# Two cross-attention layers and two feed-forward layers on one core: the sums of the first attention's key chunks change engines

## The chip, the cores and the metric

The kernel runs on 1 core of one Trainium2 chip. The time is the device time of one execution in microseconds (us); several executions are taken and their median is quoted. The engines are TensorE (PE; its weight loads are shown as PEld), VectorE (DVE), ScalarE (ACT), GpSimd (POOL) and SyncE (SP), which issues DMAs. They run side by side and meet only at semaphores.

## The reference

`x` holds 2048 tokens of 256 features, the context 1601 tokens of 192. Each of two layers adds a cross attention and then a feed-forward network to `x`. Only the first cross attention is touched by the change; what matters of it is

```python
q_in = x @ Wq + _lora(x, q_down, q_up, q_alpha)
org_ctx = context[:, :end, :]                      # 1597 tokens
k_in = org_ctx @ Wk + _lora(org_ctx, k_down, k_up, k_alpha)
v_in = org_ctx @ Wv + _lora(org_ctx, v_down, v_up, v_alpha)
out = _attention(q_in, k_in, v_in)                 # 16 heads of 64, softmax over the keys
...
s = jnp.einsum('bhid,bhjd->bhij', q, k) * SCALE
p = jax.nn.softmax(s, axis=-1)
o = jnp.einsum('bhij,bhjd->bhid', p, v)
```

So for every head and query, 1597 exponentials have to be summed, and the product with the values is divided by that sum.

## The kernel before

The prologue makes queries, keys and values; then `attention` runs as "a0" (the first attention, `hp=2`, `ring=5`), the first feed-forward network follows, then `attention` again as "a1" (`hp=4`), and the last networks. `own_sum` is true for a0 alone: there the sums of exponentials are made by adds on VectorE and GpSimd.

**Blocks.** a0 goes through 8 groups of two heads and 4 blocks of 512 queries each: N = 32 blocks. The keys lie in KCH = 13 chunks of 128, so that NS = 13 steps make a block. The last chunk, number 12 (`merged`), has 61 keys, and its two heads share one tile of scores: head 0 in rows 0 to 60, head 1 in rows 64 to 124.

**PE** runs an order fixed when the kernel is built (`whole_block` under `@block.tensor`). In step st it makes the scores of chunk st (L1002; L993 for the merged chunk), the product of the probabilities of chunk st - 2 with the values (L1015), and, between them, the *items* of the next block. An item is a *look* (L963: a rough pass of scores, 400 keys for 128 queries, of which only the largest is wanted), a *turn* (L972: the row maxima turned into a row, two in a block), or the *spread* (L1023: the sums of the block before, summed over partitions). There are 32 looks in a block; the spread stands between looks 7 and 8, turn 0 behind look 18, and turn 1 at the very end, at the start of step 12. Items take three PSUM banks in rotation, so that an item waits until the item three places earlier has been read:

```python
was = None if final else last_on(bank, k, first)
```

The scores of the next block's chunk 0 wait for turn 1's row (`shifted`) and for the exponentials of chunk 12.

**ScalarE** makes the exponentials of each chunk (L1150; L1148 for the merged one) into `probs`, a ring of 5 chunks, and copies the rows of the turns (L1132). A slot of the ring is free once the values product and the add of its old chunk are done.

**VectorE** (`whole_block` under `@block.vector`) reduces each look to its maxima (L1083) and, after looks 15 and 31, these to the shifts on which the turns wait (L1087). In between, at fixed look numbers, stand other works: `join` after look 3 (L1094: sums of both engines of the block before added together), `invert` after look 20 (L849), and the adds.

**The adds** (`add_chunk`, L822 for whole chunks of 128x1024, L820 for one head's half of the merged chunk, 61x512). Adder a = 0 is GpSimd, a = 1 VectorE. Adder a sums the chunks a, a + 2, a + 4, ...; its first add takes two chunks from `probs`. GpSimd so adds chunk 2 to chunk 0, then 4, 6, 8 and 10, and both halves of chunk 12: `ADDS` = 7. VectorE adds chunk 3 to chunk 1, then 5, 7, 9 and 11: `ADDS` = 5. Each add waits for the exponentials of its newest chunk, the first also for the spread of the block before. Between its fifth and sixth add GpSimd multiplies the output of the block before by the reciprocal sums (`apply`, L865). VectorE's adds stand behind a look:

```python
if own_sum and adds < ADDS[1] and k >= UNITS * (1 + ADDERS * (adds + 1) + 1) // (NS - 1):
    add_chunk(dve, nc.vector, 1, adds, n)
```

with `UNITS` = 32 looks and `NS - 1` = 12, and what is left of them behind look 31. In the last block there are no looks.

Of the kernel before, what the change touches and what calls it, by code (L numbers as in the profile page):

```python
# [35 lines left out]
KCH = -(-CTX // P)  # L36
# [651 lines left out]
def attention(nc, mem, sem, name, hp, groups, passes, p1_rows, shift, scale, ring, attn, copies, rows, keep, next_loads=None):  # L688
# [17 lines left out]
    own_sum = hp == 2  # L706
    keys = ORG if own_sum else CTX
    narrow = 64 if own_sum else 32
    merged = KCH - 1 if own_sum else None
    rounds = hp // 2  # L710
    NS = KCH * rounds
# [6 lines left out]
    UNITS = hp * PER_HEAD  # L718
# [5 lines left out]
    ADDERS = 2  # L724
    PACED = 2
    ADDS = [len(range(a, KCH, ADDERS)) - 1 + (a == (KCH - 1) % ADDERS) for a in range(ADDERS)]
    SCORES = 2 * NS - (merged is not None)


# [36 lines left out]

    def added(c):

        return ADDS[c % ADDERS] if c == merged else max(1, c // ADDERS)

    recip, compact, inverse = keep(f"{name}_recip", [P, BLK]), keep(f"{name}_compact", [P, hp, TPB]), keep(f"{name}_inverse", [P, hp, TPB])
    if own_sum:
# [3 lines left out]
    with ExitStack() as ctx:  # L776
# [27 lines left out]

        def add_chunk(engine, ops, a, k, n):

            c = min(a + ADDERS * (k + 1), KCH - 1)
            engine.wait_ge(probs_ready, n * NS + c + 2)
            if k == 0:

                engine.wait_ge(spread_ready, n + 1)
                first = probs[:, a % ring]
            else:
                engine.wait_ge(sums_added[a], n * ADDS[a] + ADDS[a] + k)
                first = sums[a]
            if c == merged:

                j = k - (ADDS[a] - 2)
                rows = slice(64 * j, 64 * j + rows_of(c, ORG))
                ops.tensor_tensor(sums[a][rows, j, :], sums[a][rows, j, :], probs[rows, c % ring, 0, :], ALU.add).then_inc(sums_added[a], 1)  # L820
            else:
                ops.tensor_tensor(sums[a][:], first if k == 0 else first[:], probs[:, c % ring], ALU.add).then_inc(sums_added[a], 1)  # L822
# [253 lines left out]
        @block.vector  # L1076
        def _(dve):
            def reduce_look(k, m):

                j, t, quarter = k // PER_HEAD, k // QUARTERS % TPB, k % QUARTERS  # L1080
                bank = bank_of("look", k)
                dve.wait_ge(look_ready, m * UNITS + k + 1)
                nc.vector.tensor_reduce(peaks[:, j * TPB + t, quarter:quarter + 1], ps[:, bank, 0:PIECE], AX.X,  # L1083
                                        ALU.max).then_inc(look_reduced, 1)
                if k % PER_HEAD == PER_HEAD - 1:
                    dve.wait_ge(look_reduced, m * UNITS + k + 1)
                    nc.vector.tensor_reduce(shifts[:, j * TPB:(j + 1) * TPB], peaks[:, j * TPB:(j + 1) * TPB],  # L1087
                                            AX.X, ALU.max, negate=True).then_inc(shifts_ready, 1)

            def join(n):  # L1090

                for a in range(ADDERS):
                    dve.wait_ge(sums_added[a], n * ADDS[a] + 2 * ADDS[a])
                nc.vector.tensor_tensor(sums[1][:], sums[0][:], sums[1][:], ALU.add).then_inc(sums_joined, 1)  # L1094

            def whole_block(n, last=None, final=False):
                adds = 0
                for k in range(UNITS):
                    if not final:
                        reduce_look(k, n + 1)  # L1100
                    if last is not None and k == INVERT_AT:
                        invert(dve, last)
                    if own_sum and last is not None and k == JOIN_AT:
                        join(last)
                    if own_sum and adds < ADDS[1] and k >= UNITS * (1 + ADDERS * (adds + 1) + 1) // (NS - 1):
                        add_chunk(dve, nc.vector, 1, adds, n)
                        adds += 1
                for k in range(adds, ADDS[1] if own_sum else 0):
                    add_chunk(dve, nc.vector, 1, k, n)


            dve.sem_inc(out_copied, 1)
            for k in range(UNITS):
                reduce_look(k, 0)
            if own_sum:

                dve.sem_inc(sums_added[1], ADDS[1])
                dve.sem_inc(sums_joined, 1)
            whole_block(0)
            with dve.Fori(0, N - 2) as n:  # L1120
                whole_block(n + 1, n)
            whole_block(N - 1, N - 2, final=True)
            if own_sum:
                join(N - 1)

        @block.scalar
        def _(act):
            def shift_row(j, par, b, m):

                bank = bank_of("turn", j)  # L1130
                act.wait_ge(turned, m * hp + j + 1)
                nc.scalar.copy(qst[shift:shift + 1, par, j, last_stack, bass.ds(b * BLK, BLK)],  # L1132
                               ps[shift:shift + 1, bank, :]).then_inc(shifted, 1)

            def exponentials(st, n, first=False):
                k = rows_of(st // rounds, CTX)
                act.wait_ge(scores_ready, n * SCORES + min(2 * st + 2, SCORES))

                back = 0 if st >= ring else 1
                was = st - ring if st >= ring else max(s for s in range(NS) if s % ring == st)  # L1140
                if not (first and back):
                    c = was // rounds
                    act.wait_ge(values_done, (n - back) * KCH + KCH + c + 1)
                    if own_sum:
                        a = c % ADDERS
                        act.wait_ge(sums_added[a], (n - back) * ADDS[a] + ADDS[a] + added(c))
                if st == merged:
                    nc.scalar.activation(probs[:, st % ring, 0, :], ps[:, S_BANKS + 2 * (st % 2), :], ACT.Exp, scale=scale).then_inc(probs_ready, 1)  # L1148
                else:
                    nc.scalar.activation(probs[0:k, st % ring], ps[0:k, S_BANKS + 2 * (st % 2):S_BANKS + 2 * (st % 2) + 2, :],  # L1150
                                         ACT.Exp, scale=scale).then_inc(probs_ready, 1)

            def copy_spread(n):

                act.wait_ge(spread_ready, n + 1)
                act.wait_ge(sums_out, n * 16 + 16)
                nc.scalar.copy(spread_sums[:], ps[:, bank_of("spread", 0), :]).then_inc(spread_copied, 1)

            def whole_block(par, b, next_par, next_b, n, final=False):
                for st in range(AHEAD, NS + AHEAD):  # L1160
                    for j in range(hp):
                        if turn_step[j] == st and not final:
                            shift_row(j, next_par, next_b, n + 1)
                    if st < NS:
                        exponentials(st, n)
                    elif not final:
                        exponentials(st - NS, n + 1)
                    if st == spread_step:
                        copy_spread(n)
                act.wait_ge(values_done, n * KCH + 2 * KCH)  # L1170
                if own_sum:
                    nc.scalar.copy(attn[:, bass.ds(n * BLK, BLK)], ps[:, O_BANK, :]).then_inc(out_copied, 1)
                else:

                    act.wait_ge(attn_done, n + 2)
                    nc.scalar.copy(outs[:], ps[:, O_BANK, :]).then_inc(out_copied, 1)

            for j in range(2):
                start(act, first_looks[j][1::2], looks_in[j])
            if own_sum:  # L1180
                act.wait_ge(prepared, 1)
            start(act, first_rest[1::2], stacked[0])
            start(act, group_copies(1, 1)[1::2], stacked[1])

            act.sem_inc(probs_ready, 1)
            for j in range(hp):
                shift_row(j, 0, 0, 0)
            for st in range(AHEAD):
                exponentials(st, 0, first=True)
            def two_groups(i, final=False):  # L1190
                for par in range(2):
                    g = i * 2 + par
                    with act.Fori(0, BLOCKS - 1) as b:
                        whole_block(par, b, par, b + 1, g * BLOCKS + b)
                    whole_block(par, BLOCKS - 1, 1 - par, 0, g * BLOCKS + BLOCKS - 1, final=final and par == 1)

            with act.Fori(0, groups // 2 - 1) as i:
                two_groups(i)
            two_groups(groups // 2 - 1, final=True)
            if own_sum:  # L1200
                copy_spread(N)
# [843 lines left out]
```

## Time and profile before

| | |
|---|---|
| time, median of 3 executions | 2380.38 us (2376.82 to 2381.43) |
| the profiled execution | 2379.4 us |
| its span, first to last instruction | 2377.6 us |
| busy: PE, PEld, DVE | 2182.5, 1131.2, 1715.9 us |
| busy: ACT, POOL | 1147.3, 655.9 us |
| mean granted clock of TensorE, share of full | 0.958 |

The span and the engines' busy times come from one profiled execution. Matmuls are pipelined and their ends are modelled, so PE shown as busy may still wait. A timeline row gives the start in us from the span's start, the length in us, engine, line, operation and tiles; "x5" is five in a row, which may overlap by a little, and the bracket at the end is the engine's idle time ahead of it and what ended that. The first attention lies between about 237 and 1210 us.

### The profile page before, as it was taken

How to read it: one execution, taken by the hardware profiler on the slowest of the kernel's cores; microseconds unless marked ns; L12 is line 12 of the kernel's file. 1: busy time of each engine (PE TensorE's matmuls, PEld its weight loads, DVE VectorE, ACT ScalarE, POOL GpSimd, SP SyncE). 2: the span in 40 equal slices, each digit the busy share in tenths (PEclk: the TensorE clock that was granted, in tenths of full speed). 3: DMA queues.
4: the chain of work that ended last, by engine and by line, in shares of the span. 5: the costliest groups of instructions: out<-in, count | busy, mean ns of one | idle time of the engine just before them, and what ended most of it. 6: DMA issues, size and time to landing. Idle time of an engine off the chain costs nothing. (4 is left out here: it accounts for less than half of the span.)

```text
span 2377.6 us, 50938 instructions
## 1 busy us (share of the span) xinstructions
PE 2182.5 (92%) x18996; PEld 1131.2 (48%) x18996; DVE 1715.9 (72%) x3178; ACT 1147.3 (48%) x1321; POOL 655.9 (28%) x355
## 2 busy tenths in 40 slices
PE   7898999999999999999989993999999999999927
PEld 4354444444444444455566661444444444346416
DVE  5634777777777777777725775898988989544494
ACT  1112355555555555555521220577777777822591
POOL 0001255555555555555521212000000000050000
PEclk9999899999999999999989995899999999999968
DMA  6421401111111111110010005500211200010001
GB/s 204 181 94 38 101 10 42 40 42 40 42 40 42 40 42 40 42 40 11 10 50 0 14 14 96 75 12 15 51 25 35 45 11 7 12 45 0 0 0 36
DMA packets 102748, 100.03 MB, mean 42 GB/s; under 512 B 45788, under 2 KB 79042, under 8 KB 102564
## 3 DMA queue, kind: packets, MB, share of 16 engines
q1 hardware_dynamic: 90182, 84.60, 13.9%
q10 hardware_dynamic: 12382, 12.65, 2.4%
q8 instruction: 156, 2.56, 0.5%
q14 instruction: 28, 0.23, 0.0%
HBM read 60.01 MB, written 24.62 MB: 36 GB/s over the span
## 5 line engine op out<-in xcount | busy, mean ns | idle before, releaser
L1083 DVE TENSOR_REDUCE a_peaks<-ps 128x1 f32<-128x400 f32 (+1 forms) x2048 | 1053.2, 567 | 244.9 <-PE ps L963 227.6
L1150 ACT ACTIVATE a_probs<-ps 128x1024 f32<-128x1024 f32 x800 | 797.1, 1022 | 542.5 <-PE ps L1002 485.3
L1002 PE MATMUL ps<-a_qst,a_kst 97*32 97x512 bf16 (+2 forms) x6336 | 762.7, 382 | 9.5 <-ACT a_probs L1150 3.1
L963 PE MATMUL ps<-a_kst,a_qst 96*32 96x401 bf16 (+1 forms) x6144 | 721.6, 346 | 39.7 <-POOL a_outs L880 17.6
L1015 PE MATMUL ps<-a_probs,a_vst 128*64 128x512 f32 (+2 forms) x3328 | 666.5, 592 | 0.6 <-ACT a_probs L1150 0.6
L963 PEld LDWEIGHTS ps<-a_kst,a_qst 96*32 96x32 bf16 (+1 forms) x6144 | 264.9, 100 | 438.0 <-DVE a_peaks L1083 247.1
L1002 PEld LDWEIGHTS ps<-a_qst,a_kst 97*32 97x32 bf16 (+2 forms) x6336 | 306.3, 103 | 260.9 <-issue 79.9
L822 POOL TENSOR_TENSOR a_sums<-a_sums,a_probs 128x1024 f32<-128x1024 f32 x128 | 315.5, 2465 | 240.8 <-ACT a_probs L1150 240.8
L1015 PEld LDWEIGHTS ps<-a_probs,a_vst 128*64 128x64 f32 (+2 forms) x3328 | 193.0, 123 | 85.1 <-issue 37.2
L865 POOL TENSOR_TENSOR attn<-a_outs,a_recip 128x512 f32 (+1 forms) x16 | 20.5, 1279 | 613.5 <-DMA a_recip<-rows 613.5
L822 DVE TENSOR_TENSOR a_sums<-a_sums,a_probs 128x1024 f32<-128x1024 f32 x128 | 159.6, 1247 | 31.7 <-ACT a_probs L1150 31.7
L1132 ACT CAST a_qst<-ps 1x512 f32 (+1 forms) x128 | 73.8, 577 | 112.1 <-PE ps L972 87.6
L822 POOL TENSOR_TENSOR a_sums<-a_probs 128x1024 f32<-128x1024 f32 x32 | 75.4, 2355 | 175.3 <-PE ps L1023 175.3
L1772 PE MATMUL ps<-downT_q,f_up 128*128 128x256 f32 x192 | 43.9, 393 | 54.3 <-DVE f_up L1919 54.3
L820 POOL TENSOR_TENSOR a_sums<-a_sums,a_probs 61x512 f32<-61x512 f32 x64 | 81.1, 1267 | 3.7 <-ACT a_probs L1148 1.1
L865 POOL TENSOR_TENSOR qs_attn<-qs_attn,a_recip 128x512 f32 (+1 forms) x32 | 65.0, 2032 | 42.3 <-DMA a_recip<-rows 42.2
L972 PEld LDWEIGHTS ps<-identb,a_shifts 128*64 128x64 bf16 (+1 forms) x512 | 38.3, 103 | 74.7 <-DVE a_peaks L1083 44.8
L1365 POOL TENSOR_TENSOR f_hT<-f_relu 128x512 f32<-128x512 f32 x32 | 34.6, 1080 | 136.5 <-ACT f_relu L1388 136.5
L1772 PEld LDWEIGHTS ps<-downT_q,f_up 128*128 128x128 f32 x192 | 38.0, 198 | 60.6 <-issue 55.1
L1323 PE MATMUL ps<-f_pjT,f_hT 128*128 128x256 f32 x256 | 56.3, 381 | 7.5 <-POOL f_hT L1365 7.5
L1289 PE MATMUL ps<-wo,qs_attn 128*128 128x256 f32 x256 | 61.7, 397 | 0.9 <-PEq L776 0.9
L1388 ACT ACTIVATE f_relu<-ps 128x512 f32<-128x512 f32 x32 | 19.1, 596 | 84.7 <-PE ps L1312 66.7
(256 smaller groups left out, 1857.2 us busy)
## 6 DMA issues: line engine op xcount, KB each, us to landing
a_qst<-qs_attn SPq DMA_DIRECT2D x44, 256.0 KB
a_recip<-rows SPq DMA_DIRECT2D x64, 128.0 KB, 2.9
a_vst<-values SPq DMA_DIRECT2D x40, 192.0 KB
a_kst<-keys SPq DMA_DIRECT2D x36, 200.0 KB
keys<-ks SPq DMA_DIRECT2D x8, 800.0 KB, 3.4
values<-vs SPq DMA_DIRECT2D x12, 512.0 KB, 2.7
a_qst<-queries SPq DMA_DIRECT2D x18, 256.0 KB
a_recip<-rows SPq DMA_DIRECT2D x64, 64.0 KB, 2.1
```

Of the source, the lines that this page charges most:

```text
L820: ops.tensor_tensor(sums[a][rows, j, :], sums[a][rows, j, :], probs[rows, c % ring, 0, :], ALU.add).then_inc(sums_added[a], 1)
L822: ops.tensor_tensor(sums[a][:], first if k == 0 else first[:], probs[:, c % ring], ALU.add).then_inc(sums_added[a], 1)
L865: nc.gpsimd.tensor_tensor(attn[:, cols], attn[:, cols] if own_sum else outs[:], recip[:], ALU.mult).then_inc(attn_done, 1)
L963: ins = nc.tensor.matmul(ps[m0:m0 + narrow, bank, 0:PIECE], qst[0:p1_rows, par, j, 0, query:query + narrow], kst[0:p1_rows, par, j, 0, at: ...
L1002: ins = nc.tensor.matmul(ps[m0:m1, S_BANKS + 2 * (st % 2) + q, :], kst[0:rows, par, j, stack, c * P + m0:c * P + m1], qst[0:rows, par, j, ...
L1015: ins = nc.tensor.matmul(ps[width * j:width * (j + 1), O_BANK, :], vst[0:k, par, c, width * j:width * (j + 1)], probs[0:k, slot, 0 if c == ...
L1083: nc.vector.tensor_reduce(peaks[:, j * TPB + t, quarter:quarter + 1], ps[:, bank, 0:PIECE], AX.X, ALU.max).then_inc(look_reduced, 1)
L1132: nc.scalar.copy(qst[shift:shift + 1, par, j, last_stack, bass.ds(b * BLK, BLK)], ps[shift:shift + 1, bank, :]).then_inc(shifted, 1)
L1150: nc.scalar.activation(probs[0:k, st % ring], ps[0:k, S_BANKS + 2 * (st % 2):S_BANKS + 2 * (st % 2) + 2, :], ACT.Exp, scale=scale).then_in ...
L1289: nc.tensor.matmul(out, mem.attn0[:, p, cols], mem.wo[:, p, :], start=(p == 0), stop=False)
L1323: last = nc.tensor.matmul(ps[:, 6 + k, (t % 2) * D:(t % 2 + 1) * D], hT[:, f, t * P:(t + 1) * P], pjT[:, f, :], start=(f == 0), stop=(f == ...
L1772: last = nc.tensor.matmul(ps[:, u % 8, (t % 2) * D:(t % 2 + 1) * D], up[:, f, t * P:(t + 1) * P], mem.downT[:, f, :], start=(f == 0), stop ...
```

## The change

GpSimd and VectorE change places in the sums of the first attention: VectorE takes the even chunks and both halves of chunk 12 (7 adds), GpSimd the odd chunks (5 adds). Adder 0 stays GpSimd and adder 1 VectorE; `first_of` maps each to its first chunk. The look numbers behind which VectorE's adds stand follow its new chunks, and ScalarE waits for the adder that now sums the ring slot's old chunk.

```diff
     ADDS = [len(range(a, KCH, ADDERS)) - 1 + (a == (KCH - 1) % ADDERS) for a in range(ADDERS)]
+    ADDS = ADDS[::-1]
+
+    def first_of(a):
+
+        return ADDERS - 1 - a
+
...
     def added(c):
 
-        return ADDS[c % ADDERS] if c == merged else max(1, c // ADDERS)
+        return ADDS[ADDERS - 1 - c % ADDERS] if c == merged else max(1, c // ADDERS)
...
-            c = min(a + ADDERS * (k + 1), KCH - 1)
+            c = min(first_of(a) + ADDERS * (k + 1), KCH - 1)
             engine.wait_ge(probs_ready, n * NS + c + 2)
...
-                first = probs[:, a % ring]
+                first = probs[:, first_of(a) % ring]
...
-                    if own_sum and adds < ADDS[1] and k >= UNITS * (1 + ADDERS * (adds + 1) + 1) // (NS - 1):
+                    if own_sum and adds < ADDS[1] and k >= UNITS * (ADDERS * (adds + 1) + 1) // (NS - 1):
                         add_chunk(dve, nc.vector, 1, adds, n)
...
                     if own_sum:
-                        a = c % ADDERS
+                        a = ADDERS - 1 - c % ADDERS
                         act.wait_ge(sums_added[a], (n - back) * ADDS[a] + ADDS[a] + added(c))
```

## Rows read from the trace of the kernel before

**Rows 1.** The view of windows: busy time of each engine in one block.
```profile
core 0: us, PE busy (x) PEld busy (x) DVE busy (x) ACT busy (x) POOL busy (x), PEclk, DMA share, GB/s
642.25:671.81 29.56, 29.40 (x231) 14.26 (x229) 23.54 (x41) 15.09 (x18) 15.95 (x9) 1.00 0.28 69
```

**Rows 2.** The view of waits from 286 to 1200: total us, times, longest.
```profile
PEld ps L963 <- DVE a_peaks L1083: 80.1, 210, 0.9
...
DVE a_sums L1094 <- POOL a_sums L820: 4.1, 2, 3.7
```

**Rows 3.** Timeline of that block, PE: start, length, instruction, idle before it.
```profile
655.73 0.34 PE L963 MATMUL ps<-a_kst,a_qst 128*64 128x400 bf16 x2
...
657.15 0.36 PE L963 MATMUL ps<-a_kst,a_qst 128*64 128x400 bf16 x2
...
671.81 0.22 PE L972 MATMUL ps<-identb,a_shifts 128*64 128x128 bf16 x1
...
673.60 1.06 PE L1002 MATMUL ps<-a_qst,a_kst 128*64 128x512 bf16 x8
```

**Rows 4.** Timeline of that block, VectorE.
```profile
647.03 2.26 DVE L1083 TENSOR_REDUCE a_peaks<-ps 128x1 f32<-128x400 f32 x4 [2.91 <-PE ps L963]
...
653.70 1.05 DVE L1083 TENSOR_REDUCE a_peaks<-ps 128x1 f32<-128x400 f32 x2 [1.34 <-PE ps L963]
...
655.40 1.22 DVE L822 TENSOR_TENSOR a_sums<-a_probs 128x1024 f32<-128x1024 f32 x1
...
656.53 2.63 DVE L1083 TENSOR_REDUCE a_peaks<-ps 128x1 f32<-128x400 f32 x5
...
668.88 2.49 DVE L1083 TENSOR_REDUCE a_peaks<-ps 128x1 f32<-128x400 f32 x5
...
671.40 0.17 DVE L1087 TENSOR_REDUCE a_shifts<-a_peaks 128x4 bf16<-128x16 f32 x1
...
672.45 1.25 DVE L822 TENSOR_TENSOR a_sums<-a_sums,a_probs 128x1024 f32<-128x1024 f32 x1 [0.87 <-ACT a_probs L1150]
```

**Rows 5.** Timeline of that block, ScalarE: exponentials of chunks 3, 9, 10 and 11.
```profile
651.96 1.02 ACT L1150 ACTIVATE a_probs<-ps 128x1024 f32<-128x1024 f32 x1 [1.32 <-PE ps L1002]
...
666.54 1.02 ACT L1150 ACTIVATE a_probs<-ps 128x1024 f32<-128x1024 f32 x1 [1.23 <-PE ps L1002]
...
669.06 1.02 ACT L1150 ACTIVATE a_probs<-ps 128x1024 f32<-128x1024 f32 x1 [1.50 <-DVE a_sums L822]
...
671.30 1.02 ACT L1150 ACTIVATE a_probs<-ps 128x1024 f32<-128x1024 f32 x1 [1.22 <-PE ps L1002]
```

**Rows 6.** Timeline of that block, GpSimd.
```profile
652.72 2.35 POOL L822 TENSOR_TENSOR a_sums<-a_probs 128x1024 f32<-128x1024 f32 x1 [3.96 <-PE ps L1023]
...
670.24 2.36 POOL L822 TENSOR_TENSOR a_sums<-a_sums,a_probs 128x1024 f32<-128x1024 f32 x1 [2.42 <-ACT a_probs L1150]
...
672.57 2.25 POOL L865 TENSOR_TENSOR qs_attn<-qs_attn,a_recip 128x512 f32 x1
```

**Rows 7.** Timeline of the last block, which has no looks: GpSimd, then VectorE.
```profile
1185.21 2.36 POOL L822 TENSOR_TENSOR a_sums<-a_probs 128x1024 f32<-128x1024 f32 x1 [3.50 <-PE ps L1023]
...
1188.08 2.79 POOL L822 TENSOR_TENSOR a_sums<-a_sums,a_probs 128x1024 f32<-128x1024 f32 x1 [0.51 <-ACT a_probs L1150]
...
1185.36 3.29 DVE L822 TENSOR_TENSOR a_sums<-a_probs 128x1024 f32<-128x1024 f32 x1 [2.39 <-ACT a_probs L1150]
...
1205.63 1.23 DVE L1094 TENSOR_TENSOR a_sums<-a_sums 128x1024 f32<-128x1024 f32 x1 [3.71 <-POOL a_sums L820]
```

**Rows 8.** Groups by line: count | busy us, mean ns | idle before.
```profile
L820 POOL TENSOR_TENSOR a_sums<-a_sums,a_probs 61x512 f32<-61x512 f32 x64 | 81.1, 1267 | 3.7 <-ACT a_probs L1148 1.1
...
L1674 DVE TENSOR_TENSOR x_sb<-ps,x_sb 128x512 f32<-128x512 f32 x8 | 5.4, 688 | 34.8 <-PE ps L1604 34.8
```

**Rows 9.** A gap on PE: its timeline, and the window around it.
```profile
498.39 0.36 PE L963 MATMUL ps<-a_kst,a_qst 128*64 128x400 bf16 x2 [1.23 <-issue]
...
498.00:502.00 4.00, 3.60 (x32) 2.01 (x34) 3.14 (x5) 1.65 (x2) 0.17 (x1) 1.00 0.32 70
```

## The prediction

> **What bounds the kernel now.** I read the busy time of one block first, then who waited for whom, then one block's timeline engine by engine, then the last block. A block of the first attention takes 29.56 us, and there TensorE (PE) shows 29.40 us busy at full clock, VectorE (DVE) 23.54, GpSimd (POOL) 15.95 [rows 1]. So PE sets the pace; but the ends of matmuls are modelled, so the page's busy share hides short waits. The view of waits shows the one that matters: PE's loading of look weights waited 80.1 us for VectorE's reductions (210 times), while VectorE waited for GpSimd's merges only 4.1 us [rows 2]. So VectorE is not the bound on average (6.0 us idle a block), but it is at certain places, and the block has to be walked.
>
> A look needs one of three PSUM banks, so PE may issue look 12 only once VectorE has reduced look 9, look 14 once look 11 is reduced, and so on (the spread takes a place between looks 7 and 8). The reader can see it once: look 11's reduction starts at 656.53 and takes 0.57 [rows 4]; look 14's matmul starts at 657.15 [rows 3], 0.05 after it. The second place is the end of the block: VectorE's last `shifts` reduction ends at 671.57 [rows 4] and PE's second turn starts at 671.81 [rows 3], 0.24 later, with no gap on PE before it. There VectorE and PE arrive together; nothing is spare. Behind that turn in PE's queue stand the merged scores, a values product and the next block's first scores, which also wait for the row that ScalarE writes from the turn.
>
> **The change, part by part.** Where VectorE's adds stand: before, the thresholds 32x4, 6, 8, 10/12 put them behind looks 10, 16, 21, 26, and chunk 11's after look 31. After, 32x3, 5, 7, 9, 11/12 give looks 8, 13, 18, 24, 29, and both merges after look 31. So five full adds instead of four lie ahead of the block's last shift, and each is one step of the key chunks earlier in the queue. No DMA, no instruction of PE and none of ScalarE is added.
>
> *First add (chunks 0 and 2), behind look 8.* GpSimd's first add now takes chunks 1 and 3, so it waits for chunk 3's exponential, which ends at 651.96 + 1.02 = 652.98 [rows 5]; the spread, which lets today's first add go at 652.72 [rows 6], is done by then. GpSimd starts 0.16 after an exponential (669.06 + 1.02 to 670.24) and takes 2.36 [rows 5, 6]: 653.14 to 655.50. VectorE reduces look 8 at 653.70 and the next thing follows 0.48 later [rows 4]: its add starts at 654.18, in the middle of GpSimd's. What happens then is shown in the last block, where both engines have nothing else to do. GpSimd's add ran from 1185.21 to 1187.57; VectorE's, started 1185.36, took 3.29 instead of 1.22 and ended at 1188.65, 1.08 after GpSimd's end; GpSimd's next, started 1188.08 behind VectorE's, was lengthened from 2.36 to 2.79 [rows 4, 7]. So the two do not run at once: the later waits. VectorE's first add then ends at 655.50 + 1.08 = 656.58. The next reduction starts 0.09 before an add's end (655.40 + 1.22 against 656.53 [rows 4]): look 9 at 656.49, reduced at 657.06, and PE's look 12 at 657.11 instead of 655.73 [rows 3]. **1.38 us** lost. Bounds: 0.21 if nothing blocks (add 654.18 to 655.40, look 9 done 655.88, look 12 at 655.94), 2.42 if GpSimd's add had just begun. I take 1.38, as both starts hang on PE's own order.
>
> A rule read against this: the note under VectorE Performance Modes, Mode Summary (the Trainium skill, Advanced Engine Details and Errata) has GpSimd and two-port vector instructions block each other, and its table gives tensor_tensor no two-port mode. By that note the add would not be blocked, and the sum would be the 2417 below. The tail's row speaks against that reading here; the Trainium skill's GPSIMD Engine Reference (Specifications) also counts VectorE instructions with two SBUF inputs, as this add is, and the trace agrees with 3.29 against 1.22 us.
>
> *Second to fourth adds (behind looks 13, 18, 24).* PE is now 1.38 late, and the exponentials with it. From 656.49 VectorE needs 21 looks (9 to 29) at 0.48 and three adds at 1.13 (655.40 to 656.53 [rows 4]), 13.5 us, so it could be at 670.0, 1.5 ahead of the exponential on which the fifth add waits (below): in between it waits for PE again, not PE for it. The second add starts about 0.9 before GpSimd's (chunk 5), so there GpSimd waits, which holds nobody. Cost nothing; the cover is that 1.5 us, and what exceeds it is lost one for one.
>
> *Fifth add (chunk 10), behind look 29.* Chunk 10's exponential ends at 669.06 + 1.02 + 1.38 = 671.46 [rows 5]; VectorE follows an exponential by 0.13 (672.32 to 672.45 [rows 4, 5]): add at 671.59, look 30 1.13 later at 672.72, look 31 at 673.20, shifts 0.59 on (671.40 less 670.81, the fifth of the reductions that begin at 668.88 [rows 4]) at 673.79, done 673.96, turn at 674.20. PE by its own order would be there at 671.81 + 1.38 = 673.19. **1.01 us** more. GpSimd's add of chunk 9 ends at 666.54 + 1.02 + 1.38 + 0.16 + 2.36 = 671.46 [rows 5, 6], just ahead, so it does not block. This second loss does not depend on the first: the add waits for an exponential, which moves with PE.
>
> *Both merges, to VectorE after look 31.* GpSimd's cost 1.27 each; a VectorE add of 512 columns from another line took 0.69 [rows 8]; half of 1.22 is 0.61. I take 0.69, bounds 0.61 and 1.27. The cover is VectorE's idle stretch at the block's start, 2.91 us ahead of look 0 [rows 4]. Chunk 12's exponential is done just ahead of PE's 673.60 [rows 3], now about 675.99. GpSimd adds chunk 11 until 671.30 + 1.02 + 1.38 + 0.16 + 2.36 = 676.22 [rows 5, 6]; then merge one to 676.8, GpSimd's multiplication 1.12 longer (674.82 less the add's end 673.70 [rows 4, 6]) to 677.9, merge two to 678.5. Look 0 comes to VectorE at 647.03 + 29.56 + 2.39 = 678.98 [rows 1, 4]. Hidden by 0.5. At 1.27 each they would be 0.7 late.
>
> *GpSimd loses both merges.* VectorE's join hardly waits for them [rows 2]; only in the tail, where it waited 3.71 us [rows 7]. There the two merges come to VectorE behind the same blocked adds; I count 1 us gained.
>
> **Sum.** 1.38 + 1.01 = 2.39 us in each of the 31 blocks that reduce looks of a following one: 74.1 us. The profiled execution took 2379.4 (span 2377.6 and 1.8 around it), 1.0 below the median: 2379.4 + 74.1 - 1.0 = 2452.5; I say **2453**. A block would then take 31.95.
>
> **The rivals.**
> - *The adds do not block each other in the middle of a block.* Then 0.21 + 1.01 = 1.22 a block: 2379.4 + 37.8 - 1.0, about 2416 to 2417. For it: overlaps in today's middle blocks cost VectorE under 0.04 (1.25 at 672.45 [rows 4]). Against: those overlaps are short, and rows 7.
> - *A third wait.* The merges at 1.27 are 0.7 late at look 0; VectorE has some room before the spread, so I let 0.5 of it reach PE: 0.5 x 31 = 15.5 more, 2468.
> - *The clock falls.* PE's gaps become up to 1.4 us twice a block. In the stretch at 498 PE had a gap of 1.23 and the granted clock stayed 1.00 [rows 9]. If one 2.3 us step a block ran at the lower of the two levels, 71 us more: 2524.
> - *All of it is hidden.* VectorE has 6.0 us idle a block and gets two merges of 0.69 in place of one full add moved: 2379.4 - 1.0 = 2378. It decides if VectorE reaches the last shift with 1 us to spare; the 0.24 between shift and turn says it does not, and the idle time lies at the block's start.
> - *Faster.* Merges leave the slow engine (1.27 to 0.69), and joins stop waiting: 4.1 us in the blocks and the tail's 3.71, so 2371.6. It decides if those waits lie on the path and the two new ones do not. The Trainium skill (GPSIMD Engine Reference, Engine selection) says to put elementwise work with two inputs on VectorE for being some twice as fast; the two durations agree, but they are of work that nobody waits for.
>
> **How the numbers follow.** Forecast 62% (its own range 2440 to 2465, from overlaps off by 0.4 us a block), not blocked 13%, third wait 9%, clock 4%, hidden 7%, faster 5%. A measurement of this kernel tells about 0.2% (4.8 us) from no change. Faster 5%, within it 7%, slower 88%. The range 2410 to 2470 takes in the first three cases and leaves out 16%.
>
> **What would show it.** In the changed kernel: block period 31.9; VectorE's first add of a block near 2.4 us instead of 1.22, started while GpSimd's runs; look 12 late by 1.4; the second turn 2.7 us behind the end of chunk 10's exponential instead of 1.7; merges of 0.7 to 1.8 with blocking, ended ahead of look 0; joins without a wait. Wrong if VectorE's first add keeps 1.22, if PE reaches the turn without a gap, or if VectorE enters a block late.

## The result, and the profile after

The changed kernel takes 2442.8 us (median of 4; 2439.93 to 2446.12) against 2379.3 us of the kernel before on the same chip: ratio 1.0273, 95% interval 1.026 to 1.0286. It is slower by 63.5 us; the forecast was 2453 with a range of 2410 to 2470. One execution of a kernel below (merges in the other order) took 3292.6 us at a mean granted clock of 0.646, and its ratio leaves that execution out.

The added lines move the line numbers by 6: looks are L969, VectorE's look reductions L1089, the shifts L1093, turns L978, scores L1008, whole adds L828, merges L826, the join L1100.

One block of the changed kernel in the view of windows; it answers to [rows 1]:

```profile
700.77:732.56 31.79, 29.75 (x230) 14.39 (x232) 27.22 (x43) 15.09 (x17) 13.53 (x7) 1.00 0.13 35
```

A block takes 31.79 us instead of 29.56, at the full clock (1.00). PE's instructions are the same, and it shows 29.75 us busy against 29.40; most of the 2.23 us is time in which it waits. The view of waits names it, for PE alone, from 286 to 1240 (total us, times, longest):

```profile
PE ps L969 <- DVE a_peaks L1089: 36.5, 30, 1.2
PE ps L978 <- DVE a_shifts L1093: 20.9, 30, 0.8
```

Two places, each once in a block: a look that waits for VectorE's reduction of an earlier look, and a turn that waits for the shifts. PE's timeline in this block, which answers to [rows 3], shows where they stand:

```profile
702.46 1.06 PE L1008 MATMUL ps<-a_qst,a_kst 128*64 128x512 bf16 x8
...
710.14 1.02 PE L1029 MATMUL ps<-a_sums,ones 128*64 128x512 f32 x4
...
713.42 1.02 PE L1021 MATMUL ps<-a_probs,a_vst 128*64 128x512 f32 x4
715.66 0.36 PE L969 MATMUL ps<-a_kst,a_qst 128*64 128x400 bf16 x2 [1.22 <-DVE a_peaks L1089]
...
732.47 0.30 PE L978 MATMUL ps<-identb,a_shifts 128*64 128x128 bf16 x2 [0.69 <-DVE a_shifts L1093]
...
734.25 1.06 PE L1008 MATMUL ps<-a_qst,a_kst 128*64 128x512 bf16 x8
```

The first and the last row are the first scores of two blocks, 31.79 apart. Look 12 at 715.66 stands 13.20 us behind the first of them; before it was 655.73 - (673.60 - 29.56) = 11.69 [rows 1, 3]: 1.51 us lost. From look 12 to the second turn it is 16.81 us, before 671.81 - 655.73 = 16.08: 0.73 lost. From the turn to the next scores it is 1.78, before 1.79. So 2.24 us, the whole difference, lies between the first scores and the second turn.

Not all of the 1.51 us belongs to the wait at look 12. The spread, which stands ahead of it, is late already. In the block before the change it stood here:

```profile
651.60 1.02 PE L1023 MATMUL ps<-a_sums,ones 128*64 128x512 f32 x4
```

That is 7.56 us behind the first scores; now (L1029) it is 7.68. So 0.12 us is lost ahead of the spread, and 1.39 between the spread and look 12.

Behind both waits stands VectorE. Its rows in this block answer to [rows 4], those of GpSimd below them to [rows 6], and those of ScalarE, the exponentials of chunks 3 and 10, to [rows 5]:

```profile
712.24 0.57 DVE L1089 TENSOR_REDUCE a_peaks<-ps 128x1 f32<-128x400 f32 x1 [1.34 <-PE ps L969]
712.73 2.39 DVE L828 TENSOR_TENSOR a_sums<-a_probs 128x1024 f32<-128x1024 f32 x1
715.04 2.48 DVE L1089 TENSOR_REDUCE a_peaks<-ps 128x1 f32<-128x400 f32 x5
...
730.01 1.23 DVE L828 TENSOR_TENSOR a_sums<-a_sums,a_probs 128x1024 f32<-128x1024 f32 x1 [0.26 <-ACT a_probs L1156]
731.16 1.05 DVE L1089 TENSOR_REDUCE a_peaks<-ps 128x1 f32<-128x400 f32 x2
732.24 0.17 DVE L1093 TENSOR_REDUCE a_shifts<-a_peaks 128x4 bf16<-128x16 f32 x1
734.32 2.54 DVE L826 TENSOR_TENSOR a_sums<-a_sums,a_probs 61x512 f32<-61x512 f32 x2 [1.91 <-ACT a_probs L1154]
737.25 2.27 DVE L1089 TENSOR_REDUCE a_peaks<-ps 128x1 f32<-128x400 f32 x4 [0.38 <-PE ps L969]
```

```profile
711.68 2.35 POOL L828 TENSOR_TENSOR a_sums<-a_probs 128x1024 f32<-128x1024 f32 x1 [7.16 <-ACT a_probs L1156]
...
732.29 2.35 POOL L828 TENSOR_TENSOR a_sums<-a_sums,a_probs 128x1024 f32<-128x1024 f32 x1 [2.40 <-ACT a_probs L1156]
734.60 1.72 POOL L871 TENSOR_TENSOR qs_attn<-qs_attn,a_recip 128x512 f32 x1
```

```profile
710.50 1.02 ACT L1156 ACTIVATE a_probs<-ps 128x1024 f32<-128x1024 f32 x1 [1.44 <-PE ps L1008]
...
728.87 1.02 ACT L1156 ACTIVATE a_probs<-ps 128x1024 f32<-128x1024 f32 x1 [1.50 <-PE ps L1008]
```

Chunk 3's exponential ends at 711.52; GpSimd's first add starts 0.16 later and runs to 714.03. VectorE's, behind look 8, starts at 712.73 in its middle and ends at 715.12, 1.09 after GpSimd's: 2.39 us instead of 1.22. Look 9 is reduced at about 715.6, and look 12 follows at 715.66. At the block's end the fifth add starts at 730.01, 0.12 after chunk 10's exponential (729.89); two looks and the shifts follow it, done at 732.41; the turn starts 0.06 later. The merges start 0.12 behind chunk 12's exponential, run beside GpSimd's add (to 734.64) and its multiplication, and end at 736.86; VectorE is then idle for 0.38 until look 0, so they do not make it late. The 0.12 us ahead of the spread come from the merges all the same, by way of the join; the kernels with only the merges moved show it below.

In the last block the join no longer waits; it answers to the last of [rows 7]:

```profile
1271.90 1.22 DVE L1100 TENSOR_TENSOR a_sums<-a_sums 128x1024 f32<-128x1024 f32 x1
```

It stands 5.24 us behind the last merged scores (1266.66), before 5.99 (1205.63 less 1199.64).

From the start of the first attention to the last block's merged scores the profiled execution takes 67.8 us more; the whole span only 60.3 (2437.9 against 2377.6). Most of that difference is behind it: from those scores to the end it is 1171.2 us against 1178.0. There the code is the same, and in the eight kernels below that stretch takes 1171.2 to 1177.7 us, so this looks like a difference between executions; no run here shows it to be more.

### The profile page after: what moved, and what is told of

It reads as the page before. It is cut to its first block and busy times, and to the rows that moved or that the text cites. A ratio compares the mean times of both kernels' runs of the same rounds, so it can differ in the third digit from the quotient of the medians.

```text
span 2437.9 us, 50937 instructions
## 1 busy us (share of the span) xinstructions
PE 2189.4 (90%) x18996; PEld 1134.3 (47%) x18996; DVE 1828.6 (75%) x3242; ACT 1147.2 (47%) x1321; POOL 554.9 (23%) x291
## 5 line engine op out<-in xcount | busy, mean ns | idle before, releaser
L1089 DVE TENSOR_REDUCE a_peaks<-ps 128x1 f32<-128x400 f32 (+1 forms) x2048 | 1052.8, 566 | 161.8 <-PE ps L969 148.4
L969 PE MATMUL ps<-a_kst,a_qst 96*32 96x401 bf16 (+1 forms) x6144 | 732.7, 347 | 74.5 <-DVE a_peaks L1089 38.5
L1008 PE MATMUL ps<-a_qst,a_kst 97*32 97x512 bf16 (+2 forms) x6336 | 771.1, 382 | 8.1 <-ACT a_probs L1156 3.3
L1021 PE MATMUL ps<-a_probs,a_vst 128*64 128x512 f32 (+2 forms) x3328 | 673.3, 592 | 0.6 <-ACT a_probs L1156 0.6
L969 PEld LDWEIGHTS ps<-a_kst,a_qst 96*32 96x32 bf16 (+1 forms) x6144 | 275.2, 100 | 480.0 <-DVE a_peaks L1089 294.4
L1008 PEld LDWEIGHTS ps<-a_qst,a_kst 97*32 97x32 bf16 (+2 forms) x6336 | 308.4, 103 | 250.6 <-issue 66.1
L828 POOL TENSOR_TENSOR a_sums<-a_sums,a_probs 128x1024 f32<-128x1024 f32 x128 | 304.4, 2378 | 348.1 <-ACT a_probs L1156 348.1
L1021 PEld LDWEIGHTS ps<-a_probs,a_vst 128*64 128x64 f32 (+2 forms) x3328 | 199.2, 123 | 85.8 <-issue 37.3
L828 DVE TENSOR_TENSOR a_sums<-a_sums,a_probs 128x1024 f32<-128x1024 f32 x128 | 158.1, 1235 | 14.2 <-ACT a_probs L1156 14.1
L828 POOL TENSOR_TENSOR a_sums<-a_probs 128x1024 f32<-128x1024 f32 x32 | 76.2, 2381 | 251.8 <-ACT a_probs L1156 251.8
L826 DVE TENSOR_TENSOR a_sums<-a_sums,a_probs 61x512 f32<-61x512 f32 x64 | 80.2, 1253 | 61.0 <-ACT a_probs L1154 59.7
L978 PEld LDWEIGHTS ps<-identb,a_shifts 128*64 128x64 bf16 (+1 forms) x512 | 36.1, 104 | 104.3 <-DVE a_peaks L1089 51.8
L978 PE MATMUL ps<-identb,a_shifts 128*64 128x128 bf16 (+1 forms) x512 | 51.4, 224 | 30.8 <-DVE a_shifts L1093 24.1
L828 DVE TENSOR_TENSOR a_sums<-a_probs 128x1024 f32<-128x1024 f32 x32 | 75.1, 2346 | 3.4 <-PE ps L1029 3.4
L871 POOL TENSOR_TENSOR qs_attn<-qs_attn,a_recip 128x512 f32 (+1 forms) x32 | 54.5, 1703 | 28.6 <-DMA a_recip<-rows 28.6
```

What stands on the lines that cost most here:

```text
L871: nc.gpsimd.tensor_tensor(attn[:, cols], attn[:, cols] if own_sum else outs[:], recip[:], ALU.mult).then_inc(attn_done, 1)
L969: ins = nc.tensor.matmul(ps[m0:m0 + narrow, bank, 0:PIECE], qst[0:p1_rows, par, j, 0, query:query + narrow], kst[0:p1_rows, par, j, 0, at: ...
L978: ins = nc.tensor.matmul(ps[shift:P, bank, t * P:(t + 1) * P], shifts[:, i * TPB + t:i * TPB + t + 1].to_broadcast([P, P - shift]), mem.id ...
L1008: ins = nc.tensor.matmul(ps[m0:m1, S_BANKS + 2 * (st % 2) + q, :], kst[0:rows, par, j, stack, c * P + m0:c * P + m1], qst[0:rows, par, j, ...
L1021: ins = nc.tensor.matmul(ps[width * j:width * (j + 1), O_BANK, :], vst[0:k, par, c, width * j:width * (j + 1)], probs[0:k, slot, 0 if c == ...
```

## The experiments

Theory: two adds on VectorE and GpSimd exclude each other, which makes look 12 late; and the fifth add, ahead of the last shift, makes the turn late. Rivals: VectorE's load costs, wherever it stands; or the merges do. A block's time is given as the median distance between the merged scores of neighbouring blocks.

**Only the merges move** (to the kernel before):

```diff
-    ADDS = [len(range(a, KCH, ADDERS)) - 1 + (a == (KCH - 1) % ADDERS) for a in range(ADDERS)]
+    ADDS = [5, 7]
...
-        return ADDS[c % ADDERS] if c == merged else max(1, c // ADDERS)
+        return ADDS[1] if c == merged else max(1, c // ADDERS)
...
-                        a = c % ADDERS
+                        a = 1 if c == merged else c % ADDERS
```

Expected: 

> Only the merges move: VectorE keeps the odd chunks at their old places and takes both halves of chunk 12 behind look 31; GpSimd keeps the even chunks. Theory (the loss comes from two places, the first add blocked behind GpSimd's and a fifth add ahead of the block's last shift): neither place is touched, so a block stays at 29.56 to 29.7 us and the time at 2378 to 2383. Rival (VectorE's load is what costs, wherever it stands): the merges are the only work added to VectorE, so most of the 63 us comes with them, 2410 or more.

Measured: 2377.3 us, ratio 1.0001 (0.9989 to 1.0012); 29.68 us a block. VectorE's rows at the block's turn:

```profile
701.26 2.36 DVE L820 TENSOR_TENSOR a_sums<-a_sums,a_probs 61x512 f32<-61x512 f32 x2
704.13 2.27 DVE L1083 TENSOR_REDUCE a_peaks<-ps 128x1 f32<-128x400 f32 x4 [0.51 <-PE ps L963]
706.43 1.22 DVE L1094 TENSOR_TENSOR a_sums<-a_sums 128x1024 f32<-128x1024 f32 x1
```

VectorE carries 2.36 us more in a block and is still 0.51 us early at look 0. The load alone makes no look late: the rival falls. A block is 0.12 us longer, and that is the delay of the join (tested below with the merges in the other order).

**Only the chunks change engines** (to the changed kernel):

```diff
-    ADDS = ADDS[::-1]
+    ADDS = [7, 5]
...
-        return ADDS[ADDERS - 1 - c % ADDERS] if c == merged else max(1, c // ADDERS)
+        return ADDS[0] if c == merged else max(1, c // ADDERS)
...
-                        a = ADDERS - 1 - c % ADDERS
+                        a = 0 if c == merged else ADDERS - 1 - c % ADDERS
```

Expected: 

> Only the chunks change engines: VectorE takes the even chunks at the changed kernel's places, GpSimd the odd ones and both merges. Theory: both losses are there (1.39 and 0.73 us a block), so a block takes about 31.7 us and the time is 2437 to 2443. Rival (the merges on VectorE cost): VectorE has no more work than before the change, so the time is near 2379.

Measured: 2446.5 us, ratio 1.0287 (1.0269 to 1.0305), a little over the expected 2443; 31.76 us a block. PE's waits, from 286 to 1240:

```profile
PE ps L969 <- DVE a_peaks L1089: 39.4, 30, 1.6
PE ps L978 <- DVE a_shifts L1093: 20.9, 30, 0.8
```

Both waits are there whole, without a merge on VectorE. The loss belongs to the exchange of the chunks. The spread is now on time (7.56), and from there to look 12 it takes 5.60 us, 1.47 more than before; the 0.08 above the changed kernel's 1.39 were not traced further.

**GpSimd's first add waits for VectorE's** (to the changed kernel, in `add_chunk`):

```diff
                 engine.wait_ge(spread_ready, n + 1)
+                if a == 0:
+                    engine.wait_ge(sums_added[1], n * ADDS[1] + ADDS[1] + 1)
```

Expected: 

> The changed kernel, but GpSimd's first add of a block waits for VectorE's first add. Theory (the two adds exclude each other, and VectorE came second): VectorE's first add falls from 2.35 to about 1.22 us, PE gets look 12 about 1.2 us earlier, a block takes 30.6 us and the time is 2404 to 2412. Rival (VectorE's first add is slow for another reason, such as its operands, or look 12 waits for something else): 2.35 us stays, and the time is 2443 or more, as a wait was added.

Measured: 2407.3 us, ratio to before 1.0124 (1.0104 to 1.0144); 30.61 us a block. The two added lines move the later line numbers by 2. VectorE's first add in one block, then GpSimd's, then PE's largest wait from 286 to 1200:

```profile
726.84 1.22 DVE L830 TENSOR_TENSOR a_sums<-a_probs 128x1024 f32<-128x1024 f32 x1
```

```profile
728.14 2.36 POOL L830 TENSOR_TENSOR a_sums<-a_probs 128x1024 f32<-128x1024 f32 x1 [9.49 <-DVE a_sums L830]
```

```profile
PE ps L980 <- DVE a_shifts L1095: 20.3, 29, 0.8
```

The same add at the same place now takes 1.22 us instead of 2.39 (the expectation's 2.35 is GpSimd's add), the wait at the look is gone and that at the turn stays. An added wait made the kernel 35 us faster. From the spread to look 12 it is 4.34 us: 0.21 above the kernel before, exactly the prediction's lower bound for an add that nothing blocks.

**The fifth add behind the last shift** (to the changed kernel):

```diff
-                    if own_sum and adds < ADDS[1] and k >= UNITS * (ADDERS * (adds + 1) + 1) // (NS - 1):
+                    if own_sum and adds < 4 and k >= UNITS * (ADDERS * (adds + 1) + 1) // (NS - 1):
```

Expected: 

> The changed kernel, but VectorE's fifth add (chunk 10) stands behind look 31 and the last shift instead of look 29. Theory: PE's wait at the second turn (0.69 us) goes, so a block takes 31.07 us and the time is about 2420; as the merges then stand behind one more add, VectorE may come up to 0.4 us late to look 0, which would make it 31.4 and 2430. Rival (the turn is late because VectorE is late throughout): no gain, 2443.

Measured: 2430.3 us, ratio 1.0208 (1.0184 to 1.0231); 31.32 us a block. PE's largest wait from 286 to 1220, and below it VectorE at the block's turn:

```profile
PE ps L969 <- DVE a_peaks L1089: 38.6, 44, 1.2
```

```profile
727.32 3.53 DVE L826 TENSOR_TENSOR a_sums<-a_sums,a_probs 61x512 f32<-61x512 f32 x2 [0.93 <-ACT a_probs L1154]
730.88 2.02 DVE L1089 TENSOR_REDUCE a_peaks<-ps 128x1 f32<-128x400 f32 x4
```

The wait at the turn is gone. But the merges now start 1.29 us ahead of the end of GpSimd's add (728.61) instead of 0.32 ahead, take 3.53 us instead of 2.54, and VectorE comes to look 0 without idle time: late. From look 12 to the second turn it is 15.96 us instead of 16.81, 0.85 gained; but the spread stands 8.05 us behind the first scores instead of 7.68, so 0.37 is given back.

**Both repairs** (to the changed kernel; the two diffs above together).

Expected: 

> The changed kernel with both repairs: GpSimd's first add waits for VectorE's first, and VectorE's fifth stands behind the last shift. Theory (two separate losses that add up): the 1.18 us a block of the one and the 0.47 us of the other are both gained, 31.79 - 1.18 - 0.47 = 30.14 us a block and about 2392 us; what stays over the kernel before is the first merge's blocking behind GpSimd's add, which makes VectorE late to look 0 and the spread by up to 0.5 us. Rival (the losses overlap, each repair gaining what the other would): 30.6 us a block, 2407.

Measured: 2390.4 us, ratio 1.0046 (1.0032 to 1.0061); 30.15 us a block. PE's largest wait from 286 to 1200:

```profile
PE ps L971 <- DVE a_peaks L1091: 2.9, 19, 0.2
```

The two repairs gain 1.64 us together, and 1.18 + 0.47 = 1.65 one by one: two losses, independent of each other. Cut into four stretches, the blocks show where each edit acts (us, the median over the blocks of each trace):

| kernel | first scores to spread | to look 12 | to the second turn | to the next first scores |
|---|---|---|---|---|
| before | 7.56 | 4.13 | 16.08 | 1.79 |
| changed | 7.68 | 5.52 | 16.81 | 1.79 |
| only the merges move | 7.68 | 4.13 | 16.07 | 1.80 |
| only the chunks move | 7.56 | 5.60 | 16.81 | 1.79 |
| GpSimd's first add second | 7.68 | 4.34 | 16.80 | 1.79 |
| fifth add behind the last shift | 8.05 | 5.52 | 15.96 | 1.79 |
| both repairs | 8.06 | 4.34 | 15.96 | 1.80 |

What both repairs leave over the kernel before, 0.59 us, is 0.50 ahead of the spread and 0.21 for the unblocked add, less 0.12 that PE waits less behind look 12.

**The merges in the other order** (to the kernel with only the merges moved):

```diff
-                j = k - (ADDS[a] - 2)
+                j = ADDS[a] - 1 - k
```

Expected: 

> The kernel of the first experiment (only the merges on VectorE) with the two halves of chunk 12 added in the other order: rows 64 to 124 first, rows 0 to 60 last. There a block took 29.68 us, 0.12 more than before the change, as VectorE's join began 0.11 later behind look 3. Theory (an instruction whose SBUF input starts in another quarter of the partitions than that of the last one reading SBUF has to wait for the one ahead of it): now the last merge starts in row 0, as the join does, and a block takes 29.56 us again, a time about 3 us lower than the first experiment's. Rival (the 0.12 comes from the merges' lateness): 29.68 stays.

Measured: 2376.8 us, ratio 0.9985 (0.9974 to 0.9996); 29.56 us a block. VectorE at look 0 and at the join, then the last block's join:

```profile
711.44 2.27 DVE L1083 TENSOR_REDUCE a_peaks<-ps 128x1 f32<-128x400 f32 x4 [0.51 <-PE ps L963]
713.62 1.22 DVE L1094 TENSOR_TENSOR a_sums<-a_sums 128x1024 f32<-128x1024 f32 x1
```

```profile
1209.78 1.23 DVE L1094 TENSOR_TENSOR a_sums<-a_sums 128x1024 f32<-128x1024 f32 x1
```

The merges are as late as there (0.51 idle ahead of look 0), but the join starts 2.18 us behind the first reduction instead of 2.30, and the 0.12 us are gone: the order, not the lateness, made them. The last block's join stands 4.84 us behind its merged scores (1204.94); before the change it was 5.99.

**Chunk 11's values product ahead of the next scores** (to the kernel before, on PE):

```diff
                     meets = st % rounds == rounds - 1 and c >= 0
+                    early = own_sum and st == NS
+                    if early:
+                        values(c, par, n)
...
-                    if meets:
+                    if meets and not early:
                         values(c, par, n)
```

Expected: 

> The kernel before the change, with one thing moved on PE: in a block's last step the values product of chunk 11 stands ahead of the next block's first scores instead of behind them. Theory (behind the second turn PE waits for the row on ScalarE and for chunk 12's exponential, some 0.5 us that nothing fills): the product needs only chunk 11's exponential, fills the wait, and a block takes 29.05 us, the time 2363 (2360 to 2368). Rival (VectorE, at 23.5 us busy, or ScalarE sets the period there): 29.56 stays, 2379.

Measured: 2370.9 us, ratio 0.9966 (0.9954 to 0.9978); 29.25 us a block. Faster, but by 0.31 us a block and not 0.51. PE behind the next block's first scores:

```profile
699.28 1.23 PE L1002 MATMUL ps<-a_qst,a_kst 128*64 128x512 bf16 x8
700.15 1.21 PE L1015 MATMUL ps<-a_probs,a_vst 128*64 128x512 f32 x4
701.01 0.33 PE L963 MATMUL ps<-a_kst,a_qst 128*64 128x400 bf16 x1
...
701.20 0.33 PE L963 MATMUL ps<-a_kst,a_qst 128*64 128x400 bf16 x1
```

The two matmuls of a look, which in the kernel before mostly start together, here start 0.19 apart, so each look is whole that much later, and VectorE follows. Look 0 comes 0.88 us earlier behind the first scores (1.73 instead of 2.61), the spread only 0.70 (6.86 instead of 7.56): 0.18 are lost in between. That would account for most of the 0.20 that is missing, but was not tried by itself.

**Both harmless edits** (the kernel before with the merges moved in the swapped order, and the values product first).

Expected: 

> The kernel before the change with the two edits that did no harm: both merges on VectorE in the swapped order, and the values product of chunk 11 ahead of the next block's first scores. Theory: the merges stay hidden ahead of look 0 (VectorE had 0.51 us idle there, of which PE now takes 0.31), so a block takes 29.25 us as with the values product alone, and the tail's 1.6 us come on top: about 2369 against 2371. Rival (the merges now make VectorE late to look 0): 29.4 us a block or more, 2374.

Measured: 2367.0 us, ratio 0.9952 (0.994 to 0.9964); 29.25 us a block. The lowest time here, but the interval overlaps that of the values product alone (0.9954 to 0.9978), so the times do not show what the merges add. The traces show what they change. In the kernel with the values product alone, VectorE's joins waited for GpSimd's merges (from 286 to 1200):

```profile
DVE a_sums L1097 <- POOL a_sums L820: 9.9, 7, 3.7
```

Here no join waits, although GpSimd's multiplication, which stands ahead of those merges, waits for its DMA as long in both kernels (15.1 us, 8 times). The last block's join stands 5.00 us behind its merged scores instead of 6.13: 1.13 earlier, of the 1.6 that were expected.

## Why the prediction was right, and where it was off

- *Where the loss is:* look 12 and the second turn, as predicted; the single edits show each by itself.
- *First add blocked, 1.38:* 1.39. The add took 2.39 us (2.40 by the walk), and look 12 came 1.51 late, of which 0.12 belongs to the join (below). The blocking is shown: with GpSimd second the add took 1.22, and 0.21 of the 1.39 was left. So the rival of adds that do not block falls. The note under VectorE Performance Modes, Mode Summary (the Trainium skill, Advanced Engine Details and Errata) has GpSimd and two-port vector instructions block each other. The prediction drew that rival's sum from it; the measured 2.39 us decide against that reading. The Trainium skill's GPSIMD Engine Reference (Specifications), which counts two SBUF inputs, agrees with 2.39 against 1.22.
- *Second to fourth adds, nothing:* PE's waits in the changed kernel show no third place.
- *Fifth add, 1.01:* 0.73. This is the term that was mis-sized. I took the 0.24 us between shifts and turn as the delay of a release (the time from the end of what an instruction waits for to its start), and so nothing as spare. But the turn can follow 0.06 after the shifts, so 0.18 was spare; the prediction's own row at look 14 had shown 0.05. Another 0.12: chunk 10's exponential ends 14.23 us behind look 12 instead of 14.35, as short waits of PE in between fell away (look 14, for one, stands 1.23 us behind look 12 instead of 1.42). 1.01 - 0.18 - 0.12 = 0.71.
- *Merges hidden by 0.5:* by 0.38, and so at no cost at look 0. But a cost was put at nothing that was there: they delay the join by 0.11 us and with it the spread by 0.12. With the merges alone this costs 0.12 us a block, and their other order takes it away; in the changed kernel a block is only 0.03 longer with them (31.79 against 31.76), as the stretch to look 12 is 0.08 shorter there.
- *The tail, 1 us gained:* the join comes 0.75 earlier.
- *The sum, 2.39 a block:* 2.23. It came this close partly by luck: 0.28 too much at the turn stands against 0.12 missing at the join. 31 times the difference is 5 of the 10 us between 2453 and 2442.8. The other 5 were not settled; in the two profiled executions the stretch behind the first attention, whose code is the same, differs by 6.8.
- *The other rivals:* the third wait did not come in the changed kernel, but its mechanism is real: with the fifth add moved, VectorE was late to look 0 and lost 0.37 a block. The clock stayed at its upper level: 1.00 from 286 to 1200 in both traces. Hidden and faster fell for this change; of the faster one a little may hold for the merges by themselves: in the swapped order the ratio is 0.9985, its interval ends just below 1, and there the last block's join comes 1.15 us earlier.

## What to carry to other kernels

VectorE and GpSimd, adding from the same memory, were not two independent workers here: place such adds so that they do not meet, or let the one go first for which others wait, and read the meeting from the timeline (an instruction much longer than its kind, ending just behind another engine's). Ahead of an instruction that other engines wait for, such as the last reduction of a block, one more operation can cost its length less what is spare there (here 0.73 us for an add of 1.23), however idle its engine is on average (4.6 us of this block). And read spare time from the release itself: the distance between two events is a delay only where the second was really waiting.

## What the runs showed of the hardware

A VectorE add with both inputs in SBUF and a GpSimd add did not run at once, though neither reads or writes a chunk or a sum of the other: whichever started second did its work behind the first. VectorE ended 1.08 to 1.09 us behind GpSimd's end for 1024 columns (1.22 alone), in the middle of a block as in the last block; GpSimd ended 2.22 behind VectorE's (2.36 alone; 1188.08 + 2.79 against 1185.36 + 3.29 [rows 7]). So the engines do not meet only at semaphores.

VectorE can start an instruction while the one ahead ends: the join started 0.07 us ahead of the last look's end (649.22 against 647.03 + 2.26 [rows 4]). With merges that end in rows 64 to 124 it started 0.03 behind (706.43 against 704.13 + 2.27); with the merges swapped, so that rows 0 to 60 come last, 0.09 ahead again (713.62 against 711.44 + 2.27). The Trainium skill (VectorE: DVE Perf Modes, Two Vector instructions with no wait between them) says, as a model, that an instruction is held until all earlier ones have finished when its input starts in another group of 32 partitions than the last input read from that memory. The looks in between read PSUM, and the runs agree: 0.03 behind against 0.07 to 0.09 ahead.
